# Post-norm decoder block with masked and differential attention: moving five jobs of a software pipeline by one or two slots

## What was changed

Only slot numbers of the default plan change. The transposes of x1 move from slot 42 to 44, and the first block of the q projection of cross attention from 45 to 46. The last of the four splits of the second half of the self heads moves from slot 13 to 14, and two mask scans from 13 to 14 and from 17 to 18. The tail's stages from the routing scores to the first output block move one slot later; this puts the feed-forward matmuls in slot 23 and the GELU in slot 24, where the second late q block (`Q2_LATE`) also stands.

```diff
--- before.py
+++ after.py
@@ -58,10 +58,10 @@
     K2_LATE: dict = field(default_factory=lambda: {6: 0, 16: 1})
     Q2_LATE: dict = field(default_factory=lambda: {20: 0, 24: 1})
     V2_LATE: int = 9
-    SPLIT1_LATE: dict = field(default_factory=lambda: each(7, 2))
+    SPLIT1_LATE: dict = field(default_factory=lambda: {7: 0, 9: 1, 11: 2, 14: 3})
     T1_LATE: dict = field(default_factory=lambda: each(11, 2))
     K2_EARLY: dict = field(default_factory=lambda: {41: 0, 42: 1})
-    Q2_EARLY: dict = field(default_factory=lambda: {45: 0, 51: 1})
+    Q2_EARLY: dict = field(default_factory=lambda: {46: 0, 51: 1})
     V2_EARLY: int = 38
     AMP: dict = field(default_factory=lambda: each(26, 3))
     SUMS: dict = field(default_factory=lambda: each(28, 3))
@@ -73,7 +73,7 @@
     COS_AT: int = 42
     SPLIT1_EARLY: dict = field(default_factory=lambda: each(47, 3))
     T1_EARLY: dict = field(default_factory=lambda: each(49, 3))
-    SCANS: tuple = (0, 2, 4, 5, 7, 8, 10, 12, 13, 16, 17, 19, 21, 23, 25, 26, 28, 29, 31, 33, 35, 36, 38, 39, 43, 45, 48, 52, 54, 57, 60, 62)
+    SCANS: tuple = (0, 2, 4, 5, 7, 8, 10, 12, 14, 16, 18, 19, 21, 23, 25, 26, 28, 29, 31, 33, 35, 36, 38, 39, 43, 45, 48, 52, 54, 57, 60, 62)
     LAST_BACK: int = 3
     MEAN_AT: int = 7
     RMS_AT: int = 8
@@ -81,14 +81,14 @@
     WO2_AT: tuple = (12, 13)
     STATS2_AT: int = 14
     NORM2_AT: int = 14
-    ROUTE_AT: int = 17
-    X2T_AT: int = 18
-    SROW_AT: int = 20
-    FFN_AT: int = 22
-    GELU_AT: int = 23
-    RANK_AT: dict = field(default_factory=lambda: {21: (0,), 22: (1,), 23: (2,), 24: (3,)})
-    SELECT_AT: int = 24
-    OUT_AT: dict = field(default_factory=lambda: {25: (0,), 27: (1,), 28: (2,), 30: (3,)})
+    ROUTE_AT: int = 18
+    X2T_AT: int = 19
+    SROW_AT: int = 21
+    FFN_AT: int = 23
+    GELU_AT: int = 24
+    RANK_AT: dict = field(default_factory=lambda: {22: (0,), 23: (1,), 24: (2,), 25: (3,)})
+    SELECT_AT: int = 25
+    OUT_AT: dict = field(default_factory=lambda: {26: (0,), 27: (1,), 28: (2,), 30: (3,)})
     STATS3_AT: int = 31
     NORM3_AT: int = 33
     ATT1_AT: int = 34
@@ -96,7 +96,7 @@
     STATS1_AT: int = 37
     NORM1_AT: int = 39
     X1_AT: int = 40
-    X1T_AT: int = 42
+    X1T_AT: int = 44
     LOAD_X: int = 16
     LOAD_CTX: int = 22
     LOAD_XT: int = 46
```

## The program it belongs to

```python
# 1. causal self attention on amplitude and phase
q_amp, k_amp = rms(softplus(x @ Wq_amp.T)), rms(softplus(x @ Wk_amp.T))
q_phi, k_phi = pi * tanh(x @ Wq_phi.T), pi * tanh(x @ Wk_phi.T)
scores = (q_cos @ k_cos + q_sin @ k_sin) / sqrt(16) * exp(score_log_scale)   # q_cos = q_amp * cos(q_phi), ...
x1 = layernorm(x + softmax(causal(scores)) @ (x @ Wv.T) @ Wo.T)
# 2. differential cross attention, two score sets of 16 dims per head
q, k, v = x1 @ W_q, ctx @ W_k, ctx @ W_v
attn = softmax(q_1 @ k_1 / 4 + mask) - lam * softmax(q_2 @ k_2 / 4 + mask)
x2 = layernorm(x1 + (rmsnorm(attn @ v) * rms_scale * (1 - 0.8)) @ W_o)
# 3. the 384 of 512 tokens with the highest router score pass through the block
top = top_k(x2 @ w_router, 384)
out = layernorm(x2.at[top].set(gelu(x2[top] @ w_block)))
```

## The kernel as it stood

| | |
|---|---|
| time, median of 3 runs | 1427.95 us (1425.83 to 1428.91) |
| the profiled execution | 1427.81 us, span 1426.2 us, granted clock 0.949 |
| TensorE matmul busy | 1186.0 us, 83% |
| VectorE busy | 899.1 us, 63% |
| ScalarE busy | 902.2 us, 63% |
| share of the chain that ended last | PE 54%, DVE 22%, ACT 9%, issue 8%, DMA 5% |
| exponential of one cross group (L833) | 512 of them, mean 1025 ns |

### Its profile

How to read it: one execution, slowest core, us unless ns; L and a number is a source line. 1 busy time by engine, 2 the same in 40 slices (tenths; PEclk the granted TensorE clock), 3 DMA queues, 4 the chain that set the end, 5 groups by cost and what they waited for, 6 DMA issues and landing times.

```text
span 1426.2 us, 21413 instructions
## 1 busy us (share of the span) xinstructions
PE 1186.0 (83%) x7586; PEld 499.4 (35%) x7586; DVE 899.1 (63%) x2359; ACT 902.2 (63%) x1023; POOL 436.8 (31%) x506
## 2 busy tenths in 40 slices
PE   5686789888898889978888888988899888889764
PEld 2343333424333343423334243333434233323213
DVE  4637554667566765667566676677656675646655
ACT  5452666685656857667566857578576675656661
POOL 6234113512344222522236122442225222300120
PEclk9797799999999999999999999999999999999896
DMA  5004476474837656475645747376654756688710
GB/s 173 1 1 77 127 170 174 113 205 119 195 108 166 177 131 163 127 174 152 172 115 127 203 124 186 117 151 188 136 161 127 172 138 169 187 197 239 265 58 16
DMA packets 104893, 206.84 MB, mean 145 GB/s; under 512 B 10384, under 2 KB 66320, under 8 KB 104784
## 3 DMA queue, kind: packets, MB, share of 16 engines
q1 hardware_dynamic: 103696, 201.51, 54.3%
q0 software_dynamic: 1088, 3.93, 0.7%
HBM read 184.43 MB, written 20.97 MB: 144 GB/s over the span
## 4 chain that ended last, share of the span: by engine, by line
PE 54%; DVE 22%; ACT 9%; issue 8%; DMA 5%; POOL 2%; SPq 1%; DVEq 0%; ACTq 0%; POOLq 0%
PE psM L1565 18%; PE psO L1723 11%; PE psM L1576 7%; PE psM L1636 6%; PE psS L1702 5%; ACT ex L833 4%; PE psO L1684 4%; PE psS L1669 3%; ACT ex L825 2%; DMA scratch<-stag 2%; DVE mask_t L1007 2%; DMA mask_t<-mask_dram 2%; DVE stag L1111 2%; DVE work L1057 1%; DVE stag L1130 1%
## 5 line engine op out<-in xcount | busy, mean ns | idle before, releaser
L833 ACT ACTIVATE ex<-psS 128x1024 f32<-128x1024 f32 x512 | 507.9, 1025 | 282.8 <-PE psS L1702 281.3
L1723 PE MATMUL psO<-ex,vals 128*17 128x512 f32 x2048 | 280.5, 620 | 19.2 <-issue 8.3
L694 POOL TENSOR_SCALAR_AFFINE_SELECT ex<-ex 128x256 f32<-128x256 f32 (+1 forms) x224 | 112.1, 516 | 506.2 <-ACT ex L825 505.6
L1702 PE MATMUL psS<-q_st,k_st 64*128 64x512 f16 x1024 | 197.4, 397 | 38.8 <-ACT ex L833 36.9
L1007 DVE SCALAR_TENSOR_TENSOR mask_t<-mask_t 128x512 f32<-128x512 f32 x236 | 167.8, 713 | 64.6 <-DMA mask_t<-mask_dram 64.3
L825 ACT ACTIVATE ex<-psS 128x1024 f32<-128x1024 f32 x160 | 162.6, 1022 | 5.7 <-PE psS L1669 5.5
L1702 PEld LDWEIGHTS psS<-q_st,k_st 64*128 64x128 f16 x1024 | 46.3, 93 | 294.6 <-ACT ex L833 152.9
L1130 DVE CAST stag<-psM 128x512 f16<-128x512 f32 x64 | 44.1, 690 | 143.2 <-PE psM L1636 143.2
L1576 PE MATMUL psM<-ident,stag 128*128 128x128 f16 x1024 | 79.0, 229 | 61.1 <-DVE stag L1115 26.6
L1669 PE MATMUL psS<-q_st,k_st 128*128 128x384 f16 (+3 forms) x512 | 99.2, 309 | 23.6 <-ACT ex L825 15.6
L906 ACT ACTIVATE k_st<-psM 128x1024 f16<-128x1024 f16 x64 | 66.0, 1031 | 82.5 <-PE psM L1576 81.7
(11 more groups left out here) (145 smaller groups left out, 1787.6 us busy)
## 6 DMA issues: line engine op xcount, KB each, us to landing
mask_t<-mask_dram SPq DMA_DIRECT2D x236, 512.0 KB, 4.9
scratch<-stag SPq DMA_DIRECT2D x64, 256.0 KB, 3.2
k_st<-scratch SPq DMA_DIRECT2D x128, 128.0 KB, 6.3
q_st<-scratch SPq DMA_DIRECT2D x128, 128.0 KB, 4.0
q_st<-mask_dram SPq DMA_DIRECT2D x10, 512.0 KB, 6.7
k_st<-mask_dram SPq DMA_DIRECT2D x10, 512.0 KB, 6.3
xT<-xT_dram SPq DMA_DIRECT2D x8, 512.0 KB, 7.7
x_tok<-x_dram SPq DMA_DIRECT2D x8, 512.0 KB, 6.0
```

What stands on the lines that cost most here:

```text
L694: nc.gpsimd.affine_select(out=view, in_=view, compare_op=ALU.is_ge, fill=0.0, base=0, pattern=[[0, view.shape[1]], [1, P]], channel_multip ...
L833: nc.scalar.activation(ex2(g), pair(b, 2, g)[:, :], ACT.Exp, scale=DH ** -0.5).then_inc(sem["exps2"], 1)
L1702: i = mm(pair(b, 2, n)[:, j * BANK:(j + 1) * BANK], k_st[rows, h, kb * P:(kb + 1) * P], q_st[rows, h, :], start=True, stop=True)
L1723: ins = mm(psO[cross_side(b, q)][32 * stream:32 * stream + VW, :], vals2[:, kb, 2 * q + hh, :], ex2(2 * i + hh)[:, j * BANK:(j + 1) * BANK ...
```

## Forecast, written ahead of the run

The prediction took TensorE, busy 83% of the span, to set the pace in the steady turns. Its terms 9 + 8 - 4 = 13 us gained gave 1415 us, with a range from 1404 to 1427 us.

## Measured

Slower: a run takes 1.5% more time than it did.

The changed kernel took 1450.56 us (median of 4 runs, 1445.44 us and up; one of the four, at 1730.95 us, was disturbed and is left out of the ratio) against 1428.43 us before: ratio 1.0147, 95% interval 1.0126 to 1.0169, slower by some 21 us, or 1.5%. Its profiled execution took 1450.94 us, span 1449.3 us, granted clock 0.941 (before 0.949).

A forecast was written before the change was run, and what follows sets the result against it.

The forecast's parts named there:

- two waits to be removed: TensorE's waits in slot 43 for VectorE's copy (15.7 us) and slot 15 for the self output (16.7 us).
- a small loss at the GELU: Slot 24: the late q block would wait about 2 us; net loss 0.6 us a turn, 4 us in six.
- the two gains that did not come: 9 us from x1's transposes moving to slot 44, and 8 us from the split moving behind the self output.
- short idle stretches: TensorE's idle time at the two PSUM banks: pure loss, since ScalarE and VectorE (63% busy each) then wait in turn.
- x1's wait of 15.7 us: Slot 43: six waits of up to 2.6 us for VectorE's copy, queued behind cosines; about 60%, 9 us, should go.
- the wait for the self output: Slot 15: 2.08 us, such waits 16.7 us in all; gain 1.1 us a turn in seven turns, 8 us.
- Routing one slot later neither gains nor loses much.: The tail's routing, moved one slot later: counted as neither gain nor loss of any size.
- The forecast's way to the other side: GELU's wait lost in full, 2 us in six turns; both gains only moved to later bank claims and exponentials: 1436 us.

## Review

### Why the prediction was wrong

It forecast 1415 us, faster, from two waits to be removed and a small loss at the GELU; the kernel became 21 us slower (ratio 1.0147).

**The main cause** is the tail's move by one slot, for which the forecast had counted 4 us. Alone it makes the kernel 12.6 us slower (1439.6 us, ratio 1.0088). In the trace of the change it costs 18 us in slots 24 to 27 of six turns, at two places:

1. The first output block, in slot 26 now, meets GpSimd's amplitude products. Its two instructions take 2.6 us together instead of 0.87, and the phase projection waits 1.75 us for the copy behind them. With GpSimd's first products a slot later and all else as changed, slots 24 to 27 were 1.58 us a turn shorter, 9.5 us in six turns, and the kernel took 1437.0 us instead of 1450.6.
2. The GELU stands in the slot of the late q block, behind two exponentials and a table load; the q block waits 2.41 us instead of 0.31 (14.5 us in six waits, of which 1.17 us a turn remain as added length of slots 24 to 26). With the GELU alone back in slot 23 the kernel took 1433.2 us. That also saves waits that the kernel before had (slots 24 to 26 took 8.49 us, before the change 10.63), so those 15 us are not all a loss of the change. The two repairs were not tried together.

For the miss of the forecast the two gains that did not come weigh more. They were counted as 9 and 8 us gained and measured 3 and 4 us lost when made alone; the tail was counted as 4 us lost and measured 12.6 us.

**Step by step.**

- The forecast held TensorE's short idle stretches for pure loss, so that a wait removed is time gained, and counted 9 us for x1's wait of 15.7 us. The wait went (to 1.8 us) and the gain did not come: with x1's transposes and the first q block moved alone the kernel took 1430.2 us, ratio 1.0023. The step that failed is the one from a wait removed to time gained. TensorE reached the next slots earlier, but its next need there, the first early split, comes from VectorE, whose scans and casts now ran beside GpSimd's rotation and took 18.6 us longer; the waits for that split and for exponentials grew by 14.5 us, as much as had gone. That the rotation is the reason is read from the traces, not tested.
- Of the wait for the self output, 16.7 us, the forecast kept 8 us as a gain, since the split would delay the next stack copy by less. This delay was mis-sized: the late k block waits 14.7 us in seven turns for that copy, where 12.1 us had gone. With the split and its scan moved alone the kernel took 1430.9 us, ratio 1.0027.
- For the GELU it counted a wait of about 2 us, but 0.6 us a turn net. The mechanism was right and the wait nearly (2.41 us); net it is 1.17 us a turn in the trace.
- "Routing one slot later neither gains nor loses much." This put the rest of the tail at nothing without a reason, and did not ask what runs beside the moved stages. The first output block's collision with GpSimd was in it, some 9.5 us.

The forecast's way to the other side, that the gains only move to later bank claims and the GELU's wait is lost in full, was put at 1436 us and came nearest; its own terms, 12 us on 1428, make 1440 us. It lacked the collisions. The three moves alone sum to 1.0088, 1.0027 and 1.0023, that is 1.0138 against 1.0147 measured: they add up within their intervals.

**VectorE beside GpSimd.** The trace of the changed kernel shows which instructions lengthen: scans (two inputs in SBUF) from 0.68 to 1.78 us, two casts between tiles in SBUF from 0.48 to 2.01 us, the output block from 0.87 to 2.6 us. A cast out of PSUM does not: the one at 791.42 us (L1130) took 0.69 us as elsewhere, inside a product of GpSimd from 790.39 to 792.11 us, and none of the 64 took over 0.693 us, though 21 of them overlap products of GpSimd. The Trainium skill, page "SBUF — State Buffer", section "Who interferes with whom", says that VectorE instructions with two SBUF inputs, and some copies and tensor_scalar in their faster mode, share a port pair with GpSimd, and that the later of the two blocks until the other ends. The trace agrees: L1296, begun at 732.52 us inside GpSimd's product of 732.14 to 733.72, ended at 733.87, and in the kernel before a scan that began 0.08 us ahead of a product kept its 0.68 us while the product took 1.73 instead of 1.26 us.

**Open.** The clock's share was not isolated; TensorE's busy time, 8.7 us longer for the same matmuls, is a sign of its size, not a measure of it. Why the tail alone regains some 4 us outside slots 24 to 27 was not found either; 2.5 us of it are in slots 20 to 23.

### What to carry to other kernels

A wait removed is worth only what the next wait on the same engine leaves: follow the engine to its next need, and name who serves it, before counting a gain. Moving a job by a slot moves it in the order of every engine that it uses; look up what GpSimd runs at the new place when the job is a VectorE operation on SBUF, and which of the two starts first, and whether the consumer in that slot can be served before the engine's regular work. An in-order ScalarE can take a table load while it idles behind the matmuls that feed the function: with the GELU in the slot of its matmuls, the next q block had no wait for it, against 2.41 us one slot later.

### What the hardware showed that was not expected

- A bank wait of 2.3 us cost more than itself. In the stretch where the late k block took 3.68 instead of 1.99 us, the granted clock was 0.54 of full, which is nearly all at the lower of the two levels, 1.2 GHz; TensorE had been idle for 2.32 us just before, and the clock at 1.00 in the 10 us up to then. The kernel before paid this too, behind its wait of 2.08 us (0.50 in the 3.4 us from 684.2), so the cost moved with the wait; behind it the clock fell in three of turns 1 to 6 before and in five after. Over the span TensorE's busy time, for the same matmuls, went from 1186.0 to 1194.7 us. The granted clock of the span went from 0.949 to 0.941 in the profiled executions; over the three runs behind the ratio it was 0.941 to 0.951, and over the runs of the kernel before 0.946 to 0.956, so this difference is not clear.
- A VectorE instruction on SBUF beside a GpSimd one took up to about four times its time: 0.35 to 1.35 us (L1296). VectorE's busy time grew by 28.0 us, though no instruction was added.
